# Attention on one core: operands of all head pairs prepared once per batch and passed through DRAM

**Profile.** The page is one execution under the profiler, slowest core; times in us unless marked ns, Lnnn a source line. Parts: engine busy times, 40 slices in busy tenths (PEclk is TensorE's granted clock), DMA queues, the critical chain, the costliest instruction groups (busy, mean ns, idle before and its releaser), DMA issues. The chain is left out here.

```text
span 771.6 us, 11290 instructions
## 1 busy us (share of the span) xinstructions
PE 653.8 (85%) x3068; PEld 447.5 (58%) x3084; DVE 575.7 (75%) x1166; ACT 413.9 (54%) x724; POOL 335.4 (43%) x284
## 2 busy tenths in 40 slices
PE   3899998779889798749999979798788785689997
PEld 2566755445545454436666657566557664467774
DVE  5878777899898989486867667777737776776774
ACT  2333433868778786313442447576554334367785
POOL 3300000556565564360200067576543332558886
PEclk9999999999999999788999989999999989899999
DMA  7100000000000000030000000000000000000000
GB/s 264 68 1 1 0 1 1 0 1 2 1 1 0 0 1 1 24 120 0 1 0 1 0 1 0 2 0 0 1 0 1 0 1 0 1 1 14 14 14 15
DMA packets 7580, 10.73 MB, mean 14 GB/s; under 512 B 1136, under 2 KB 6000, under 8 KB 7152
## 3 DMA queue, kind: packets, MB, share of 16 engines
q1 hardware_dynamic: 7536, 10.21, 3.9%
HBM read 9.16 MB, written 1.05 MB: 13 GB/s over the span
## 5 line engine op out<-in xcount | busy, mean ns | idle before, releaser
L455 POOL TENSOR_TENSOR work<-work,tri_s 128x256 f32<-128x256 f32 (+1 forms) x96 | 99.5, 1059 | 97.4 <-DVE work L1004 97.4
L1084 DVE SCALAR_TENSOR_TENSOR work<-bank,limit_s,work 128x512 f32<-128x512 f32 x128 | 90.3, 747 | 58.6 <-issue 24.9
L408 POOL TENSOR_TENSOR rstd<-veps,mhalf 128x4 f32<-128x4 f32 x24 | 26.3, 1095 | 190.7 <-DVE veps L754 190.2
L489 POOL TENSOR_TENSOR rot_sel_s<-work,QS 128x512 fp32r<-128x512 f32 x64 | 81.5, 1295 | 47.6 <-ACT QS L512 47.5
L627 ACT ACTIVATE work<-bank 128x512 f32<-128x512 f32 x160 | 85.9, 613 | 22.6 <-PE bank L1293 22.5
L678 ACT ACTIVATE work<-bank,tb_s 128x512 f32<-128x512 f32 x128 | 87.1, 681 | 18.4 <-PE bank L1131 18.0
L582 ACT ACTIVATE work<-bank 128x512 f32<-128x512 f32 x72 | 42.9, 598 | 81.5 <-PE bank L1131 80.2
L1223 PE MATMUL bank<-work,down_s 128*128 128x512 f32 x144 | 77.5, 621 | 5.7 <-DVE work L979 5.7
L1129 PE MATMUL bank<-xhi,up_hi 128*128 128x512 f32 (+1 forms) x144 | 73.5, 510 | 0.0
L1129 PE MATMUL bank<-xhi,tin_s 128*128 128x512 f32 (+1 forms) x128 | 65.2, 509 | 1.7 <-DVE dec L1077 1.7
L979 DVE TENSOR_TENSOR work<-work,bank 128x512 f32<-128x512 f32 x72 | 49.4, 687 | 18.5 <-PE bank L1131 16.3
(11 more groups left out here) (169 smaller groups left out, 1482.1 us busy)
## 6 DMA issues: line engine op xcount, KB each, us to landing
work<-in_pairs SPq DMA_DIRECT2D x1, 1152.0 KB, 5.3
X<-in_x SPq DMA_DIRECT2D x4, 256.0 KB, 5.5
work<-in_tout SPq DMA_DIRECT2D x1, 1024.0 KB, 6.2
work<-in_tin SPq DMA_DIRECT2D x1, 1024.0 KB, 8.3
out<-X SPq DMA_DIRECT2D x4, 256.0 KB, 2.3
work<-in_up SPq DMA_DIRECT2D x1, 896.0 KB, 6.3
work<-in_mixw SPq DMA_DIRECT2D x1, 640.0 KB, 3.9
down_s<-in_down SPq DMA_DIRECT2D x1, 576.0 KB, 7.3
```

Source lines behind the costliest of these rows:

```text
L455: nc.gpsimd.tensor_tensor(v, v, tri[:, :, 0:w], ALU.mult).then_inc(s["masked"], 1)
L489: nc.gpsimd.tensor_tensor(node_lo[i % 4], h_s[:, i % 4, :], node_hi[i % 4].bitcast(F32), ALU.subtract).then_inc(s["h_lo"], 1)
L1084: V.scalar_tensor_tensor(h_s[:, (i + c) % 4, :], bank[:, 6 + t % 2, :], limit[:, c:c + 1], act_s[:, (i + c) % 4, :], ALU.is_lt, ALU.mult). ...
```

**Starting point.**

| | before |
|---|---|
| median of the runs | 767.47 us (767.19 to 768.67) |
| profiled execution, own time | 773.37 us |
| its span in the profile | 771.6 us |
| busy TensorE (PE) | 653.8 us, 85% |
| busy weight load (PEld) | 447.5 us, 58% |
| busy VectorE (DVE) | 575.7 us, 75% |
| busy ScalarE (ACT) | 413.9 us, 54% |
| busy GpSimd (POOL) | 335.4 us, 43% |
| exponentials of attention (L627) | start from 136.9 to 309.0 us |

**Task.**

```python
c_q = x @ W_DQ
Qc = (c_q @ W_UQ).reshape(B, S, N_HEADS, D_H).transpose(0, 2, 1, 3)
Qr = rope((c_q @ W_QR).reshape(B, S, N_HEADS, D_HR).transpose(0, 2, 1, 3))
c_kv = x @ W_DKV
Kc = (c_kv @ W_UK).reshape(B, S, N_HEADS, D_H).transpose(0, 2, 1, 3)
Kr = broadcast over heads of rope((x @ W_KR)[:, None, :, :])
V = (c_kv @ W_UV).reshape(B, S, N_HEADS, D_H).transpose(0, 2, 1, 3)
scores = jnp.clip(concat(Qc, Qr) @ concat(Kc, Kr).T, -80.0, 80.0)
weights = jax.nn.softmax(jnp.where(causal, scores, -jnp.inf) / sqrt(12), axis=-1)
x = x + (weights @ V).reshape(B, S, N_HEADS * D_H) @ W_O
```

**Modification.** Queries, keys and rotary rows of all sixteen heads are prepared once per batch as twelve three-pass products, with weights that are multiplied together in the last but one batch of the first expert block. Their high and low parts are written to DRAM and read back into 64-row slots per head, eight pairs of them (QS, KS). A score product takes 36 rows of one head. The exponentials of a pair become two calls over two and three banks, as do the clips; the triangle multiplication on GpSimd is arranged for the new layout in three instructions. Values are three products per 128 tokens. The loops over the middle batches, in all blocks, are written out. Cut to its core:

```diff
-            body(0, False, True)
-            with eng.Fori(1, NB - 1) as b:
-                body(b, False, more)
-            body(NB - 1, True, more)
+            for b in range(NB):
+                body(b, b == NB - 1, b == 0 or more)
...
+            def rows_out(b):
+                for tiles, rows, done in (((q_hi, q_lo), q_rows, "q_lo"), ((k_hi, k_lo), k_rows, "k_lo")):
+                    sp.wait_ge(S["attn"][done], b + 1)
+                    for x in range(2):
+                        sp.dma_start(rows[b % 2, x, 0:DH].rearrange("d h l -> (d h) l"), tiles[x].bitcast(F32)).then_inc(s_rows, 16)
+                sp.wait_ge(S["attn"]["rot_lo"], b + 1)
+                for x, tile in enumerate((r_hi, r_lo[:])):
+                    for half, rows in enumerate((q_rows, k_rows)):
+                        sp.dma_start(rows[b % 2, x, DH:DH + DR].rearrange("d h l -> (d h) l"),
+                                     tile[64 * half:64 * half + 64, :].bitcast(F32)).then_inc(s_rows, 16)
+            def slots_in(b, half):
+                sp.wait_ge(s_rows, 128 * (b + 1))
+                if b:
+                    sp.wait_ge(S["attn"]["scores"], 2 * (NPAIR * (b - 1) + 4 * half + 4))
+                s4, n = slice(4 * half, 4 * half + 4), DH + DR
+                for j in range(2):
+                    q, k = (rows[b % 2].rearrange("x d (j s) l -> j (x d) s l", j=2)[j][:, s4, :] for rows in (q_rows, k_rows))
+                    r = 64 * j
+                    for dst, src in ((QS[r:r + 2 * n, s4, :], q), (QS[r + 2 * n:r + 3 * n, s4, :], q[0:n]),
+                                     (KS[r:r + n, s4, :], k[0:n]), (KS[r + n:r + 3 * n, s4, :], k)):
+                        sp.dma_start(dst.bitcast(F32), src).then_inc(s_slots[half], 16)
...
+            def rotated(b):
+                nc.gpsimd.tensor_tensor(lgT[:], ck_x[:], lgT[:], ALU.add).then_inc(s["rot"], 1)
+                pool.wait_ge(s["rot_hi"], b + 1)
+                nc.gpsimd.tensor_tensor(r_lo[:], lgT[:], r_hi.bitcast(F32), ALU.subtract).then_inc(s["rot_lo"], 1)
+                    def mask(b, pr, part):
+                        pool.wait_ge(s["clip"], 2 * (NPAIR * b + pr) + part + 1)
+                        if part == 0:
+                            t = pb[:, pr % 4, 0:2 * L].rearrange("p (j l) -> p j l", j=2)[:, :, 0:P]
+                            ins = nc.gpsimd.tensor_tensor(t, t, tri[:], ALU.mult)
+                        else:
+                            t = pb[:, pr % 4, 2 * L:4 * L].rearrange("p (j k l) -> p j k l", j=2, k=4)[:, :, 0:2, :]
+                            nc.gpsimd.tensor_tensor(t, t, tri[:].unsqueeze(2).to_broadcast([P, 2, 2, P]), ALU.mult)
+                            t = pb[:, pr % 4, 4 * L:5 * L].rearrange("p (j k l) -> p j k l", j=2, k=2)[:, :, 0, :]
+                            ins = nc.gpsimd.tensor_tensor(t, t, tri[:], ALU.mult)
+                        ins.then_inc(s["mask"], 1)
...
-                        for k in ks:
-                            act.wait_ge(s["scores"], 5 * (NPAIR * b + pr) + k + 1)
-                            nc.scalar.activation(pb[:, pr % 4, k * L:(k + 1) * L], bank[:, (5 * pr + k) % 4, :], ACT.Exp,
-                                                 scale=QK_SCALE).then_inc(s["exp"], 1)
+                        act.wait_ge(s["scores"], 2 * (NPAIR * b + pr) + part + 1)
+                        banks = slice(0, 2) if part == 0 else slice(2, 5)
+                        nc.scalar.activation(pb[:, pr % 4, banks.start * L:banks.stop * L], bank[:, banks, :].rearrange("p a l -> p (a l)"),
+                                             ACT.Exp, scale=QK_SCALE).then_inc(s["exp"], 1)
...
-            def queries(i, par, bk):
-            def keys(i, par, bk):
+            def queries_low(b, bk=psT):
+                dve.wait_ge(S["attn"]["q_hi"], b + 1)
+                dve.wait_ge(s_rows, 128 * b)
+                V.tensor_tensor(q_lo, bank[:, bk, :], q_hi.bitcast(F32), ALU.subtract).then_inc(S["attn"]["q_lo"], 1)
+            def roped(b, part, bk=psT):
+                V.tensor_tensor((ck_x, lgT)[part][:], bank[:, bk, :], (rope_cos, rope_sin)[part][:], ALU.mult).then_inc(S["attn"][name], 1)
...
+            def prepare(b, step, bk=psT):
+                pe.wait_ge(x_lo_ready, NB * A + b + 1)
+                shared(S["attn"][("q_lo", "k_lo", "rope_cos", "rope_sin")[step]], b + 1, bk)
+                m = (0, 3, 1, 2)[step]
+                three(bank[:, bk, :], attw_hi[:, m, :], attw_lo[:, m, :], b).then_inc(S["attn"]["prep_ps"], 1)
...
+                    def scores(b, pr, part):
+                        i = NPAIR * b + pr
+                        if pr % 4 == 0:
+                            pe.wait_ge(s_slots[pr // 4], 128 * (b + 1))
+                        pe.wait_ge(s["exp"], at_least(2 * i - 1 + part))
+                        order = (((0, 0, 0, 0), (1, 0, 1, 0)),
+                                 ((1, 2, 4, L // 2), (0, 3, 2, 0), (1, 3, 3, 0), (0, 1, 2, P), (1, 1, 3, P), (0, 2, 4, 0)))[part]
+                        for j, kt, bk, col in order:
+                            r = slice(64 * j, 64 * j + 3 * (DH + DR))
+                            if (j, kt) == (0, 2):
+                                pe.wait_ge(s["half"], i + 1)
+                            ins = mm(bank[:, bk, col:col + L - P * kt], KS[r, pr, kt * P:(kt + 1) * P], QS[r, pr, kt * P:L], start=True, stop=True)
+                            if (j, kt) == (1, 2):
+                                ins.then_inc(s["half"], 1)
+                        ins.then_inc(s["scores"], 1)
...
                         for pr in range(NPAIR):
                             if nxt:
-                                queries(nb, npr, i)
-                                keys(nb, npr, i)
-                            scores(b, pr, (0, 1))
+                                scores(nb, npr, 0)
                             if pr > 1 or not first:
                                 values(b, pr, 0)
-                            scores(b, pr, (2, 3, 4))
+                            if nxt:
+                                scores(nb, npr, 1)
+                            if pr < 4 and not last:
+                                prepare(b + 1, pr)
```

More of the change, by code:

```diff
@@ L123, in lay_out @@
     out["ebias"] = np.tile(g["L0_ffn_expert_bias"][None, :], (P, 1))
-    kr = g["L0_attn_W_KR"]
+    heads = list(range(0, NH, 2)) + list(range(1, NH, 2))
     swap = [1, 0, 3, 2]
[L127 to L153, removed]
+    uq, uk = (g[k].reshape(DL, NH, DH)[:, heads].transpose(0, 2, 1).reshape(DL, P) for k in ("L0_attn_W_UQ", "L0_attn_W_UK"))
+    qr = g["L0_attn_W_QR"].reshape(DL, NH, DR)[:, heads]
+    aw = np.zeros((P, 9, P), f)
+    aw[:DL, 0], aw[:DL, 4] = g["L0_attn_W_DQ"].T, g["L0_attn_W_DKV"].T
+    aw[:DL, 1], aw[:DL, 5], aw[:DL, 6] = uq, uk, g["L0_attn_W_UV"]
+    for c, dims in enumerate(([0, 1, 2, 3], swap)):
+        aw[:DL, 2 + c, :P // 2] = qr[:, :, dims].transpose(0, 2, 1).reshape(DL, P // 2)
+        aw[:, 7 + c, P // 2:] = np.repeat(g["L0_attn_W_KR"][:, dims], NH, axis=1)
+    out["attw"] = aw.reshape(P, -1)
     out["wo"] = g["L0_attn_W_O"]
@@ L249, in macaron @@
         path_raw = work[:, 15 * L:15 * L + P]
-        rot_raw = work[:, 16 * L:18 * L]
+        attw_raw = raw[:, 0:9 * P]
         tout = work[:, 16 * L:20 * L].rearrange("p (a b) -> p a b", a=NCH)
@@ L291, in macaron @@
         s_tout = sem("tout_loaded")
-        s_pairs = sem("pairs_loaded")
-        s_raw = {k: sem(k + "_raw_loaded") for k in ("latent", "tin", "mixw")}
+        s_raw = {k: sem(k + "_raw_loaded") for k in ("attw", "tin", "mixw")}
+        s_rows = sem("qk_rows_in_dram")
+        s_slots = [sem("first_pairs_loaded"), sem("last_pairs_loaded")]
         s_late = sem("late_consts_loaded")
@@ L300, in macaron @@
         y_sb, y_ps = sem("y_in_sbuf"), sem("y_token_major")
-        w_hi = {k: sem(k + "_hi_ready") for k in ("up", "pairs")}
-        w_ready = {k: sem(k + "_split") for k in ("up", "router", "sel", "latent", "pairs", "tin", "mixw", "path", "rot", "tout")}
+        w_hi = {k: sem(k + "_hi_ready") for k in ("up", "attw")}
+        w_ready = {k: sem(k + "_split") for k in ("up", "router", "sel", "attw", "tin", "mixw", "path", "tout")}
         setup_v, setup_p = sem("vector_setup"), sem("pool_setup")
@@ L348, in after_mix @@
         def after_mix(p, b):
-            return p > 0 and PHASES[p - 1] == "mix" and isinstance(b, int) and b == 0
+            return p > 0 and PHASES[p - 1] == "mix" and b == 0
         def at_least(value):
@@ L384, in _ @@
                 sp.dma_start(t[:].rearrange("p a b -> p (a b)"), d[name]).then_inc(s_late, 16)
-            sp.dma_start(rot_raw, d["rot_sel"]).then_inc(s_late, 16)
             sp.dma_start(path_raw, d["path"]).then_inc(s_late, 16)
             sp.wait_ge(w_ready["up"], 2)
-            sp.dma_start(raw[:, 0:2 * P], d["latent"]).then_inc(s_raw["latent"], 16)
-            sp.dma_start(raw[:, 2 * P:20 * P], d["pairs"]).then_inc(s_pairs, 16)
```

(132 more changed lines are left out.)

266 lines of the change are left out of this document (91 added, 175 removed).

**Effect.** The kernel now needs 5.8% more time.

The changed kernel takes 812.3 us (median, 811.94 to 815.01) against 768.07 us before: 1.0581 times the time, 95% interval 1.0552 to 1.0611. The profiled execution has a span of 809.8 us.

The account below looks back on a forecast made before the run. VectorE set attention's pace before; afterwards no engine alone would, with score-exponential alternation and TensorE's order holding a batch at 33 us. 767.5 - 44 (batches) + 8 (DRAM trip) - 5 (loops, first stage) = 726.5; predicted 726 us, 706 to 750.

Parts of the forecast that it names:

- a saving of 11 us in each of four attention batches: Attention: a batch falls from a 44 us stretch to an estimated 33 us, 44 us saved in all.
- The work that leaves VectorE, ScalarE and GpSimd: Attention, per batch: VectorE falls from 40.3 to about 21 us, ScalarE from 33.2 to 27; GpSimd rises from 26.0 to 29.
- The estimate of 2.5 us for the two exponentials of a pair: Attention on ScalarE: five exponentials of 0.613 us become two calls, 2.5 us a pair instead of 3.07.
- the savings that the forecast lists: Attention on ScalarE: two copies per pair, each the size of one exponential, go; exponentials take 2.5 us instead of 3.07.
- 33 us a batch: Attention: alternating scores and exponentials through five banks and TensorE's fixed order keep a batch above engine sums, at 33 us.
- no engine is alone the bound then: Attention after the change: VectorE 21, ScalarE 27, GpSimd 29, TensorE 26 to 32 us a batch, so none alone bounds it.
- TensorE at 26 to 32 us: Attention, per batch: TensorE falls from 38.4 us, with fewer products but three-pass values and preparation.
- 2 us for each batch end and at the start: DRAM trip of the prepared rows: 2 us charged at each of three batch ends and 2 at the start, 8 in all.
- a load of 1152 KB landed in 5.3 us: DRAM trip: an earlier load's measured time, cited when charging the new write and load 2 us each time.
- The strongest way to end slower: DRAM trip's small transfers take some 12 us longer per batch than the hiding work: about 775 us; chance of slower 0.08.
- 5 us from written-out loops and a lighter first block: Unrolled loops and the lighter end of the first expert stage: about 5 us saved.

**Why the prediction was wrong.**

The forecast was 726 us, from a saving of 11 us in each of four attention batches; measured were 812.3 us. The main cause is that the new attention lost its overlap and part of TensorE's clock. From the first score product to the last copy of avT (ScalarE's copy of the value products of two pairs) it took 231.1 us instead of 184.0. Of these 47.1 us more, 26.6 are time in which TensorE stood idle (53.1 instead of 26.5 us), and 20.4 are more busy time of TensorE (177.9 instead of 157.5 us), at a mean clock of 0.64 instead of 0.96. Three edits, added one after the other, took the loss away again, but not more than the loss:

| kernel | us | mean clock | whole time, us |
|---|---|---|---|
| before | 184.0 | 0.96 | 768.1 |
| changed | 231.1 | 0.64 | 812.3 |
| later batches' loads left out | 213.5 | 0.69 | 796.9 |
| and score products over 128 rows | 201.2 | 0.85 | 779.7 |
| and values and preparation ahead of the second scores | 182.9 | 0.92 | 771.0 |

(The first two columns are from one profiled execution of each, the clock from the first to the last copy of avT; the whole time is the median.) In this order of steps the loads cost 17.6 us, the 36-row products 12.3 and the order 18.3 by the profiles, and 15.4, 17.2 and 8.7 by the medians. Another order shares them out differently, since 128 rows with the loads left in shortened attention by only 9.1 us.

**The work that leaves VectorE, ScalarE and GpSimd: right to about 3 us.** VectorE was to fall to 21 us a batch, ScalarE to 27, GpSimd to be 29: a batch shows 24.1, 24.2 and 28.1. The estimate of 2.5 us for the two exponentials of a pair met 2.48. The 27 us do not come out of the savings that the forecast lists, which leave ScalarE at about 19 us before the preparation's copies.

**33 us a batch, because "no engine is alone the bound then": the step that failed.** The forecast put TensorE at 26 to 32 us and the whole batch at 33. A batch of the changed kernel took 58.2 us, of which TensorE was busy 41.9 and idle 16.3. With all three edits a batch still took 44.2 us, where the sums are 35.0 for TensorE, 24.0 for VectorE, 23.9 for ScalarE and 27.6 for GpSimd; an estimated 3 us of it are the dearer 128-row products. Before, a batch took 44.6. So there, 17 us less work on VectorE, the busiest engine before, left the batch as long as it was. The path runs through all engines in turn: scores of the next pair wait for the exponentials of this one, which hold the same five banks, exponentials for the value products that free their buffer, values for masks, masks for clips. What grew is the first of these waits. TensorE's score products waited for exponentials 2.5 us in attention before and 38.7 us in the changed kernel (total us, times, longest):

```profile
PE bank L1293 <- ACT work L627: 2.5, 4, 1.5
```

```profile
PE bank L1245 <- ACT work L624: 38.7, 27, 2.1
```

With all three edits these were still 26.8 us, and those for masks 12.1. A blocked instruction also holds what stands behind it in its engine's program: in the changed kernel ScalarE waited 28.9 us, ten times, at the copy of avT, for value products that stood behind scores; with the values moved ahead it was 7.6 us. That this chain of buffers holds the remaining 44 us is read from those waits; no run added banks or buffers, or put back the five short exponentials that released a bank each, so it is not shown.

**TensorE at 26 to 32 us, and the clock: not foreseen.** A batch of the changed kernel has 41.9 us of TensorE. The forecast took products at the durations before, from a stretch with a clock of 1.00. The clock fell to 0.50 in the first load wait and came back only in part, and the same product of 128 rows and 512 columns took 0.79 us at 0.50 (at 157.6 us) and 0.51 at 1.00 (at 255.7 us). With loads out, going from 36 to 128 rows, and nothing else but the filling of the unused rows, raised the clock from 0.69 to 0.85 and lowered the time from 796.9 to 779.7 us, although 128-row products are the slower ones at equal clock. So the form of the score products matters; whether it is the few rows, or that two products run side by side, no run separates. Whether the order of the products moves the clock too is open: the profiles show 0.85 and 0.92, but over whole runs the clock was 0.914 to 0.941 without and 0.919 to 0.938 with that edit. The Trainium skill, TensorE: Matmul & The Clock Gate, section "A second HAM failure mode: psum-queue depth-cycling", describes a kernel whose short idle times between groups of products, as it cycles through PSUM, make the clock swing between its levels. The swing is here, within a batch: 0.50 from 242 to 254 us, 1.00 from 256 to 264. From 154 to 164 us, though, the clock was 0.50 with TensorE recorded as busy throughout, so idle gaps alone do not account for it.

**2 us for each batch end and at the start, "a load of 1152 KB landed in 5.3 us": mis-sized.** At the start TensorE stood idle for 7.8 us, and the later loads cost 15.4 us of the whole time, 5 for each batch end. One batch loads 2.36 MB (8 x 192 KB and 8 x 96 KB) in sixteen transfers on one queue. The first score product needs only the first eight, together 1152 KB, as much as the load that I took as a measure. It came 11.2 us after the first of them was issued (125.55 to 136.71 us), and 12.3 us after in a later batch:

```profile
232.90 0.73 SPq L366 DMA_DIRECT2D QS<-q_rows  x2
...
245.16 0.80 PE L1245 MATMUL bank<-QS,KS 36*128 36x512 f32 x2 [6.19 <-DMA KS<-k_rows]
```

Data came in at about 143 GB/s in these stretches, against about 223 for the load of 1152 KB in 5.3 us; the other eight transfers were under way as well, and how much of the delay is theirs no run separates. The strongest way to end slower was thus named rightly, but with 12 us for each batch it was put too high, and it was not the main loss. The Trainium skill, DMA: Bandwidth & Descriptors, section "Rules for kernel authors", advises one transfer over 128 partitions rather than two over halves, as they share the same engines. Each load here covers 12 or 24 partitions; no run merged them, so what that would bring is not shown.

**5 us from written-out loops and a lighter first block: right in sign.** From the last copy of avT to the end the kernel took 452.7 us before and 442.0 us after; up to the first score product it took 134.9 and 136.7 us, with the 7.8 us of waiting for the first loads. What of this the loops brought is not separated.

**What to carry to other kernels.**

The busiest engine's sum bounds a stage from below; it forecasts the stage only if the buffers between the engines let them overlap. Here a batch of 44.2 us had no engine above 35.0 us. Before trusting a sum, follow one unit of work through the programs of all engines and ask, at each in-order engine, what the instruction in front waits for. And when products become smaller or stand idle longer, price TensorE at both clock levels, since durations from a stage at full clock need not hold.

**What the runs showed of the hardware.**

Two score products of 512 columns with 36 rows each, on partitions 0 and 64, ran side by side: together 0.50 us, while two with 128 rows took 0.73 us, both at a clock of 1.00. The rows are of the changed kernel and of the one with later loads left out, 128-row score products, and values and preparation ahead of the second scores:

```profile
258.26 0.50 PE L1245 MATMUL bank<-QS,KS 36*128 36x512 f32 x2 [0.82 <-ACT work L624]
```

```profile
205.06 0.73 PE L1250 MATMUL bank<-QS,KS 128*128 128x512 f32 x2 [0.27 <-ACT work L629]
```

That agrees with the Trainium skill, TensorEngine Tiling (Array Packing), section "Key Properties", by which such tiles work independently. What was gained on each pair of products was lost on the clock: over all of attention the score products took 56.9 us of TensorE in the changed kernel, with 36 rows, and 56.5 us in the kernel before, with 128.

One exponential read three PSUM banks in one call, at 0.84 ns for each further column (1.456 - 1.026 us for 512 columns), no more than the 0.85 ns worked out from a copy in SBUF before the change.
